# Attention chain on one core: merged head groups, and score shifts added by DVE

### What does this kernel compute?

```python
def _L0_conv_ref(x, ...):            # one head of 128 channels; L2 likewise
    xn = group_norm(x, gamma, beta)
    q, k, v = ...                    # 1x1 projections of xn
    attn = softmax(einsum('bnd,bmd->bnm', q, k) * scale)
    out = einsum('bnm,bmd->bnd', attn, v) @ Wp.T + bp
    return out + xn

def _L1_conv_ref(x, ...):            # 8 heads of 16 channels
    q, k, v = split_heads(...)       # of the group norm of x
    attn = softmax(einsum('bhqd,bhkd->bhqk', q, k))
    o = einsum('bhqk,bhkd->bhqd', attn, v)
    return o @ wp.T + bp + x

def _L3_conv_ref(x, ...):            # linear attention with normalized q and k
    ...
```

### Which lines change?

The negative maxima are no longer part of the accumulation in P_SC. Twice per image and layer a matmul writes them alone into P_SC, DVE copies them to f_shifts in SBUF, and for each of 16 score tiles DVE adds f_shifts to the three-matmul scores on their way to fp in SBUF; ScalarE's two exponentials read fp, the second in place. f_diag becomes one buffer. In block 1 eight small DMAs per image move the 16 value rows of each head of o1[1] into the unused rows of o1[0]; one division and one projection matmul per half then serve both groups. The spread constants, the semaphores and the merged weight wp1m (eight DMAs at the start) follow. All numbers of the template are other ones.

```diff
-PLACE = dict(h0=4.2, hp0=3.139, h1=111.45, hp1=2.884, ...
+PLACE = dict(h0=3.29, hp0=3.145, h1=111.61, hp1=2.861, ...
...
+            def o_move(b, h):
+                sp.wait_ge(sem.o_ev, b.at(PER.o_ev, 3 + h))
+                sp.wait_ge(sem.o_r, b.at(PER.o_r, 1))
+                for j in range(G1):
+                    sp.dma_start(o1[0][32 * j + DH:32 * (j + 1), half(h)],
+                                 o1[1][32 * j:32 * j + DH, half(h)]).then_inc(sem.o_mv[h], 16)
...
             def f_exp(b, u, layer):
-                act.wait_ge(f.sc, b.at(PER.f_sc, u + 1))
+                act.wait_ge(f.less, b.at(PER.f_less, u + 1))
...
-                act.activation(fp_hi[u % 2][:, :], P_SC[:, :], ACT.Exp,
+                act.activation(fp_hi[u % 2][:, :], fp[u % 2][:, :], ACT.Exp,
...
-                act.activation(fp[u % 2][:, :], P_SC[:, :], ACT.Exp,
+                act.activation(fp[u % 2][:, :], fp[u % 2][:, :], ACT.Exp,
...
+            def f_based(b, h, layer):
+                f = full(layer)
+                dve.wait_ge(f.base, b.at(PER.f_base, h + 1))
+                dve.tensor_copy(f_shifts[:, :], P_SC[:, :]).then_inc(f.based, 1)
+
+            def f_less(b, u, layer):
+                f = full(layer)
+                dve.wait_ge(f.sc, b.at(PER.f_sc, u + 1))
+                dve.wait_ge(f.based, b.at(PER.f_based, u // T + 1))
+                if u >= 2:
+                    dve.wait_ge(f.sum, b.at(PER.f_sum, sums_through(u - 2)))
+                    dve.wait_ge(f.plo, b.at(PER.f_plo, u - 1))
...
+                dve.tensor_tensor(fp[u % 2][:, :], P_SC[:, :], f_shifts[:, :], ALU.add)\
+                   .then_inc(f.less, 1)
...
-            def o_divide(b, g, h):
-                dve.wait_ge(sem.o_rb, b.at(PER.o_rb, 2 * g + h + 1))
-                dve.tensor_tensor(o1[g][:, half(h)], o1[g][:, half(h)], P_CHAIN[:, :], ALU.mult)\
+            def o_divide(b, h):
+                dve.wait_ge(sem.o_mv[h], b.at(PER.o_mv, PER.o_mv))
+                dve.wait_ge(sem.o_rb, b.at(PER.o_rb, h + 1))
+                dve.tensor_tensor(o1[0][:, half(h)], o1[0][:, half(h)], P_CHAIN[:, :], ALU.mult)\
                    .then_inc(sem.o_n, 1)
...
-                for g in range(2):
-                    last = mm(P_CHAIN[:, :], mat(("wp1a", "wp1b")[g]), o1[g][:, half(h)],
-                              start=g == 0, stop=g == 1)
-                last.then_inc(sem.o_pj, 1)
+                mm(P_CHAIN[:, :], wp1m[:, :], o1[0][:, half(h)]).then_inc(sem.o_pj, 1)
+
+            def f_base(b, h, layer):
+                f = full(layer)
+                pe.wait_ge(f.shift, b.at(PER.f_shift, h + 1))
+                if h:
+                    pe.wait_ge(f.less, b.at(PER.f_less, T))
...
+                mm(P_SC[:, :], ones_r[:, :], f_diag[:, :, :].rearrange("p t c -> p (t c)"))\
+                    .then_inc(f.base, 1)
 
             def f_scores(b, u, layer):
...
-                if u:
-                    pe.wait_ge(f.pexact, b.at(PER.f_pexact, u))
...
+                if kt:
+                    pe.wait_ge(f.less, b.at(PER.f_less, u))
+                else:
+                    pe.wait_ge(f.based, b.at(PER.f_based, h + 1))
...
-                mm(P_SC[:, :], k[1][:, tile(kt)], q[0][:, half(h)], start=False, stop=False)
-                if kt == 0:
-                    pe.wait_ge(f.shift, b.at(PER.f_shift, h + 1))
-                mm(P_SC[:, :], ones_r[:, :],
-                   f_diag[h][:, :, :].rearrange("p t c -> p (t c)"),
-                   start=False).then_inc(f.sc, 1)
+                mm(P_SC[:, :], k[1][:, tile(kt)], q[0][:, half(h)], start=False).then_inc(f.sc, 1)
```

More of the change, by code:

```diff
@@ L26 @@
 W3 = 2 * D3 + C
-SPREAD = 32 + 2 * G1
+SPREAD = 4 * G1
 FULL_ROW = {0: 64, 2: 96}
@@ L31 @@
 M_BREAK = 46
[L33 to L61, removed]
@@ L79 @@
[L79 to L86, removed]
+PLACE = dict(h0=3.29, hp0=3.145, h1=111.61, hp1=2.861, exp=-0.61, pv=4.25, out=5.93, ma=8.42,
+             map=2.449, mb=39.44, mbp=2.8, mc=62.15, mcp=2.378, md=105.76, mdp=2.234, me=125.29,
+             mep=2.43, read=0.3, turn1=109.77, turn0=209.72, stack0=36.62, stack1=98.72,
+             fgather0=-11.94, freturn0=-9.03, fgather2=82.64, freturn2=88.3, both=-1.25,
+             t_turn=1.05, t_neg=0.6, t_row=-99.64, sh2_0=54.6, sh0_0=116.17, sh2_1=80.03,
+             sh0_1=139.36, f2=60.27, f2p=5.156, f0=146.83, f0p=4.909, fexp=1.57, fpv=2.91,
+             fadd=3.81, fbase=-3.8, fcopy=-3.54, fless=1.05, fplo=2.37, fmove=6.45,
+             gather1=-99.67, recip1=4.36, return1=-76.65, spread10=8.92, divide10=9.62,
+             spread11=9.87, divide11=10.16, gather0=63.44, recip0=127.76, return0=64.01,
+             spread00=134.69, divide00=134.63, spread01=136.46, divide01=140.21, omv0=158.48,
+             omv1=106.63, proj0=11.18, resid0=10.71, fsum00=17.54, frow00=14.97, fsum20=142.36,
+             frow20=140.03, fvlo00=107.32, fvlo20=49.86, fspread00=42.92, fdiv00=42.37,
+             fspread20=155.56, fdiv20=156.08, fval20=38.83, fkeep20=38.91, fval00=103.43,
+             fkeep00=102.83, pval0=79.97, pkeep0=78.72, tturn0=195.82, tturned0=194.3,
+             tout0=199.22, tleave0=199.4, proj1=12.96, resid1=12.63, fsum01=21.06, frow01=20.1,
+             fsum21=146.3, frow21=145.77, fvlo01=143.19, fvlo21=62.61, fspread01=44.09,
+             fdiv01=48.91, fspread21=161.68, fdiv21=161.64, fval21=40.19, fkeep21=40.16,
+             fval01=109.85, fkeep01=106.44, pval1=82.34, pkeep1=81.19, tturn1=197.73,
+             tturned1=197.33, tout1=205.97, tleave1=209.26, fqk20=22.35, fhi20=23.21,
+             flo20=19.02, fqk00=88.91, fhi00=88.73, flo00=89.47, pqk0=68.0, phi0=67.71,
+             plo0=68.51, fqk21=32.34, fhi21=31.65, flo21=27.32, fqk01=92.26, fhi01=93.58,
+             flo01=94.82, pqk1=69.41, phi1=71.1, plo1=69.58, fqk22=34.95, fhi22=32.71,
+             flo22=33.06, fqk02=97.16, fhi02=95.65, flo02=98.07, pqk2=73.03, phi2=74.2,
+             plo2=79.92, fqk23=37.12, fhi23=35.14, flo23=49.8, fqk03=100.44, fhi03=97.51,
+             flo03=100.15, pqk3=77.04, phi3=76.18, plo3=80.55, tp0=169.95, tt0=170.04,
+             tp1=171.98, tt1=172.19, tp2=173.88, tt2=174.96, istat=17.95, iapply=19.32,
+             frecip0=29.77, pstat=55.83, pavg=59.97, pvar=60.09, papply=63.64, load=8.68,
+             gstat=69.13, gavg=82.61, gvar=83.73, gapply=84.29, frecip2=150.17, fout=160.58,
+             tnorms=176.75, tkeys=178.18, tmatrix=182.57, tkeep=182.74, tksum=185.83,
+             tscale=190.32, store=179.29)
@@ new lines @@
+HEAD_MOVE = [3.98, 1.81, 0.18, -2.55, -4.14, -5.73, -3.8, -4.06, 0.29, 1.16, 0.79, -0.66, -1.15,
[4 rows of a table added]
+MAX_MOVE = [2.26, 2.35, -0.0, 0.8, 0.8, -0.3, -1.01, -2.32, -2.13, -2.22, -2.07, -2.58, -3.05,
[4 rows of a table added]
+HEAD_SUM_MOVE = [-2.65, 2.11, 4.07, 3.22, -1.98, 2.38, 8.21, -2.97, 1.5, -1.9, 0.27, 1.66, -1.28,
+                 -2.37, -1.03, -1.61, 3.99, -1.61, 1.99, -0.65, 2.09, -0.08, -2.15, -0.92, 0.61,
+                 2.97, -1.12, -3.02, 2.56, 2.35, 0.9, 3.33]
+FULL_MAX_MOVE = {0: [-2.72, -1.7, -0.21, 1.44, -0.42, 1.65, 5.79, 5.38],
+                 2: [0.42, -0.79, -1.89, 5.64, 5.36, 4.56, 6.2, 5.92]}
@@ new lines @@
+FULL_MOVE = {0: [-2.99, -4.23, -4.45, -4.47, -1.35, -3.07, -3.36, -4.35, -2.32, 3.75, 2.41,
+                 -0.19, 2.78, 0.27, -1.9, -3.91],
+             2: [1.0, 0.44, 8.36, 6.69, 5.25, 6.12, 4.62, 1.95, 4.97, 3.37, 2.39, 3.98, 3.25,
+                 0.63, -0.7, -2.35]}
+FULL_SUM_MOVE = {0: [1.0, 2.09, 6.96, 3.04, 0.9, 0.97, -3.09, 2.0, 6.42, -2.32, 3.54, 3.3, -4.5,
+                     -4.21, -3.43, 1.02],
+                 2: [-0.06, -2.23, -0.89, -1.73, 2.06, -1.3, 2.38, 6.33, -0.32, 1.27, 4.28,
+                     -0.84, -1.08, 1.36, -1.15, -0.6]}
@@ L150 @@
     f_shift = 2
+    f_base = 2
+    f_based = 2
+    f_less = 2 * T
     f_sc = 2 * T
@@ L200 @@
     o_row = 4 * 16
-    o_rb = 4
-    o_n = 4
+    o_mv = 4 * 16
+    o_rb = 2
+    o_n = 2
     o_pj = 2
@@ L238, in __init__ @@
         self.shift = new(f"f{layer}_shift")
+        self.base = new(f"f{layer}_base")
+        self.based = new(f"f{layer}_based")
+        self.less = new(f"f{layer}_less")
         self.sc = new(f"f{layer}_sc")
@@ L309, in __init__ @@
         self.o_row = new("o_row")
+        self.o_mv = [new(f"o_mv{h}") for h in range(2)]
         self.o_rb = new("o_rb")
@@ L347, in heads_kernel @@
         const_bias = sb("const_bias", [C, 2])
-        lane_of = sb("lane_of", [C, G1])
-        zpad = sb("zpad", [C, SPREAD])
+        lane_of = sb("lane_of", [C, 2 * G1])
+        zpad = sb("zpad", [C, 2, SPREAD])
+        wp1m = sb("wp1m", [C, C])
         spread_r = sb("spread_r", [SPREAD, C], F32R)
@@ L380, in heads_kernel @@
         f_mx = {n: sb(f"f{n}mx", [C, T]) for n in (0, 2)}
-        f_diag = [sb(f"f_diag{h}", [C, T // 2, C], F32R) for h in range(2)]
+        f_diag = sb("f_diag", [C, T // 2, C], F32R)
+        f_shifts = sb("f_shifts", [C, HALF])
```

(144 more changed lines are left out.)

20 lines of the change are left out of this document (7 added, 13 removed), and 17 rows, old and new, of tables (HEAD_MOVE, MAX_MOVE).

### What does the profiler show before the change?

How to read it: one execution, slowest core, us unless ns; L and a number is a source line. 1 busy time by engine, 2 the same in 40 slices (tenths; PEclk the granted TensorE clock), 3 DMA queues, 4 the chain that set the end, 5 groups by cost and what they waited for, 6 DMA issues and landing times.

```text
span 6473.0 us, 80369 instructions
## 1 busy us (share of the span) xinstructions
PE 6135.6 (95%) x29648; PEld 2935.1 (45%) x29648; DVE 3980.8 (61%) x4659; ACT 4142.4 (64%) x5828; POOL 3434.3 (53%) x2738
## 2 busy tenths in 40 slices
PE   5789999999999999999999999999999999999986
PEld 2334444444444444444444444444444444444333
DVE  1566666666666666666666666666666666666541
ACT  2356666666666666666666666666666666666552
POOL 4236555555555555655555555555565555556333
PEclk7799999999999999999999999999999999999987
DMA  1011011011101101101101110110110110111000
GB/s 34 4 24 25 14 28 28 18 28 24 27 15 28 26 20 28 24 15 27 28 18 28 24 28 14 28 27 18 28 24 16 26 28 18 28 25 28 11 14 7
DMA packets 95783, 145.66 MB, mean 23 GB/s; under 512 B 60320, under 2 KB 62496, under 8 KB 95264
## 3 DMA queue, kind: packets, MB, share of 16 engines
q1 hardware_dynamic: 95392, 140.53, 9.9%
HBM read 18.07 MB, written 16.78 MB: 5 GB/s over the span
## 4 chain that ended last, share of the span: by engine, by line
PE 83%; DVE 9%; ACT 4%; issue 2%; POOL 1%; DMA 0%; SPq 0%; POOLq 0%; ACTq 0%; DVEq 0%
PE p_chain L1172 18%; PE p_sc L1172 16%; PE p_max L1172 15%; PE p_acc L1172 13%; PE p_full L1172 12%; PE p_head L1172 10%; DVE mx_half L1017 3%; DVE f2mx L1012 2%; ACT p L881 1%; ACT hx L765 1%; ACT fp L850 0%; ACT exact L785 0%; DVE f_num L1050 0%; DVE x L1081 0%; DVE f0mx L1012 0%
## 5 line engine op out<-in xcount | busy, mean ns | idle before, releaser
L1017 DVE TENSOR_REDUCE mx_half<-p_max 128x2 f32<-128x1024 f32 x2048 | 2508.5, 1225 | 1436.4 <-PE p_max L1172 1431.1
L881 ACT ACTIVATE p<-p_head 128x1024 f32<-128x1024 f32 x2048 | 2101.5, 1026 | 1131.4 <-PE p_head L1172 996.3
L708 POOL TENSOR_TENSOR fp_lo<-fp,fp_hi 128x512 fp32r<-128x512 f32 x1024 | 1315.1, 1284 | 1780.2 <-ACT fp L850 1773.7
L1172 PE MATMUL p_acc<-p,v 128*17 128x512 f32 x8192 | 1089.4, 611 | 0.1
L1172 PE MATMUL p_max<-ks,qs 63*128 63x512 f32 x4096 | 988.4, 479 | 69.8 <-DVE mx_half L1017 61.0
L1172 PE MATMUL p_head<-qs,ks 64*128 64x512 f32 x4096 | 971.4, 470 | 38.7 <-ACT p L881 37.9
L729 POOL TENSOR_TENSOR fsum<-fsum,fp 128x512 f32<-128x512 f32 x768 | 987.3, 1286 | 4.6
L840 ACT ACTIVATE fp_hi<-p_sc 128x512 fp32r<-128x512 f32 x1024 | 611.6, 597 | 583.9 <-PE p_sc L1172 429.6
L1172 PEld LDWEIGHTS p_head<-qs,ks 64*128 64x128 f32 x4096 | 388.4, 186 | 776.5 <-ACT p L881 428.4
L1172 PEld LDWEIGHTS p_max<-ks,qs 63*128 63x128 f32 x4096 | 387.1, 186 | 698.1 <-DVE mx_half L1017 462.1
L850 ACT ACTIVATE fp<-p_sc 128x512 f32<-128x512 f32 x1024 | 611.7, 597 | 1.2 <-POOL fsum L725 1.1
(11 more groups left out here) (184 smaller groups left out, 8431.9 us busy)
## 6 DMA issues: line engine op xcount, KB each, us to landing
qs<-cq_hi SPq DMA_DIRECT2D x128, 256.0 KB, 4.6
ks<-ck_hi SPq DMA_DIRECT2D x128, 256.0 KB, 4.6
x_in<-x_dram SPq DMA_DIRECT2D x32, 512.0 KB, 3.4
qs<-cq_lo SPq DMA_DIRECT2D x64, 256.0 KB, 4.4
ks<-ck_lo SPq DMA_DIRECT2D x64, 256.0 KB, 5.2
out_dram<-x SPq DMA_DIRECT2D x32, 512.0 KB, 2.8
zrow<-rz SPq DMA_DIRECT2D x128, 16.0 KB
cw<-packed_dram SPq DMA_DIRECT2D x1, 1178.0 KB, 5.4
```

Source lines behind the costliest of these rows:

```text
L708: pool.tensor_tensor(fp_lo[u % 2][:, :], fp[u % 2][:, :], f32(fp_hi[u % 2][:, :]), ALU.subtract).then_inc(f.plo, 1)
L881: act.activation(p1[slot][:, 2 * pr:2 * pr + 2, :], P_HEAD[:, :].rearrange("p (e n) -> p e n", e=2), ACT.Exp, scale=float(DH) ** -0.5).the ...
L1017: dve.reduce_max(mx_half[:, pr, :, t, kh], P_MAX[:, :].rearrange("p (e n) -> p e n", e=2), AX.X)\
L1172: return pe.matmul(dst, lhsT, rhs, start=start, stop=stop)
```

### How long did it take before?

| | |
|---|---|
| time, median of 3 | 6464.93 us |
| profiled execution: its time, its span | 6474.8 us, 6473.0 us |
| TensorE matmul busy | 6135.6 us, 95%, 29648 instructions |
| DVE busy | 3980.8 us, 61% |
| ScalarE busy | 4142.4 us, 64% |
| GpSimd busy | 3434.3 us, 53% |
| mean granted TensorE clock | 0.972 of full |
| chain that ended last | PE 83%, DVE 9%, ACT 4%, issue 2% |
| TensorE waits, longest in total | p_max for DVE mx_half 67.1 us; p_head for ACT 37.9 us; p_sc for ACT fp 25.1 us |

### What was expected?

TensorE was taken as the bound: some 245 us out of its stream gives 6220 us, and some 65 us charged for additions delaying reads of maxima gives 6285 us, range 6200 to 6430.

### What happened to the run time?

Faster: a run takes 2.3% less time than it did.

The kernel after took 6321.93 us (median of 4 runs, 6316.38 to 6327.2) against 6468.81 us of the kernel before (6464.25 to 6474.71): ratio 0.9773, 95% interval 0.9759 to 0.9786, 147 us faster. The profiled execution spans 6320.3 us.

What follows compares the result with a forecast made beforehand.

Steps and rivals of the forecast that it cites:

- TensorE is the bound and time taken out of its stream comes out of the whole: TensorE, busy 198.07 of 202.00 us, bounds the kernel; each microsecond removed there is saved unless a new wait replaces it.
- 1024 x 0.235 = 240: On TensorE, removing the 1024 matmuls that add negative maxima to the scores saves about 240 us.
- the projection's gain is about cancelled by the base matmuls: On TensorE, 128 added base matmuls about cancel the some 35 us saved by merging the output projection.
- up to 0.61: Output projection on TensorE: each of the 64 matmuls dropped by merging the groups was put at up to 0.61 us.
- The 64 spreading matmuls: On TensorE, merging the groups also drops 64 spreading matmuls; no time was given for them.
- some 35: Saving in us from dropping two of four output projection matmuls per image, 64 at up to 0.61 us.
- additions holding back DVE's order cost 65 us: Additions waiting for scores delay DVE's next read of maxima, then TensorE: 2 us per image, some 65 us.
- the division of the same shape: On DVE, the division with one PSUM operand takes 681 ns; used to size the added additions.
- not 23: DVE gains about 23 us of work per image from additions and copies, less divisions, reaching 153 of roughly 195.
- an image takes 202 us: A steady image was taken as 202.00 us long, with TensorE busy for 198.07 us of it.
- the estimate for the other side: If no addition overlaps a P_MAX refill, DVE needs 202 us per image, ending near 6520 us; slower: 0.13.
- its matmul term: The forecast's saving on TensorE from the 1024 removed matmuls, about 240 us.

### Why the forecast held, and which of its terms were off

**The cause of the gain.** TensorE's stream of matmuls bounds this kernel for the most part, and the change takes matmuls out of it. Left out of the kernel before with nothing in their place, the 1024 matmuls that add the negative maxima bring 138 us. In the kernel after, the matmuls that build the scores take 5.3 us less of TensorE per image (1024 matmuls out, 128 base matmuls, which write the maxima alone, in), the merged projection and spreading 2.2 us less; 3.1 us come back as longer distances around the matmuls that fill P_MAX and those that multiply by v (p_full), and an image falls from 191.1 to 186.8 us. By runs: with the head merge undone the kernel takes 6381.33 us, so the shift by DVE together with the new order brings 92 us and the merge another 59 (151 and not the measured 147, as the kernel before took 6472.93 us beside that run and 6468.81 beside the kernel after). The order alone is not the cause: the kernel before with nothing but the new order takes 7027.61 us. The forecast, 6285 us with 6200 to 6430 and faster at 0.82, held the 6321.93 us; it lay 37 us low.

**That TensorE is the bound and time taken out of its stream comes out of the whole: right in direction, too simple.** The bound is TensorE together with P_MAX, the one buffer that TensorE fills with scores and DVE reads row maxima from. With the fourth matmul left out of the kernel before, the time fell by 138 us, where 1024 x 0.235 = 240 had been put down: this was the mis-sized term. With the reads of maxima cut to an eighth and all matmuls kept, the kernel before falls by 181 us (6470.77 to 6289.62), so the reads held the kernel back on their own account (short reads also free DVE for its other work); with the fourth matmul then left out too, another 214.6 us go. The 77 us between 214.6 and 138 are what the waits for DVE's 1.22 us reads take back: between 2000 and 4000 us 22 of the 80 distances between two reads of an image are 1.81 to 1.90 us, and none is shorter; without the fourth matmul they are 23, and again none is shorter. The profile of the kernel before already had a sign of this. A matmul in mid-stream is shown as busy for 0.39 us while the next one starts 0.23 us after it, so TensorE's 95% hides short waits; but the weight loads ahead of P_MAX's matmuls had 462 us of idle time that DVE ended.

The Trainium skill, "TensorE: Matmul & The Clock Gate", section "Step-by-step: what each phase is for", says that weight loads are pulled ahead of matmuls in flight, so that the next tile's weights load while this one's matmul runs. The trace of the kernel before agrees inside a group, and shows the other case where the next group begins:

```profile
3004.19 0.19 PEld L1172 LDWEIGHTS p_sc<-f_diag,ones_r 128*128 128x128 f32 x1
...
3004.42 0.39 PE L1172 MATMUL p_sc<-f_diag,ones_r 128*128 128x512 f32 x1
3004.73 0.18 PEld L1172 LDWEIGHTS p_head<-qs,ks 64*128 64x128 f32 x2 [0.36 <-issue]
3004.73 0.50 PE L1172 MATMUL p_head<-qs,ks 64*128 64x512 f32 x2
```

The f_diag load runs 0.23 us ahead of its matmul. The load of the next group starts only with its matmul, and that matmul comes 0.31 us after the one before it; at most changes of group in this trace the distance is 0.31 to 0.43 us in place of 0.23.

**That the projection's gain is about cancelled by the base matmuls: right, with both sizes off.** One projection matmul shows as two rows of the profile, so it costs nearly 0.9 us of TensorE (3.56 us per image for four) and not up to 0.61. The 64 spreading matmuls that go were named without a price; they took 0.83 us per image, 27 us in all. The merge was worth 59 us by the run without it, where some 35 had been put down. The base matmuls cost 1.94 us per image, 62 us in all.

**That additions holding back DVE's order cost 65 us: right in kind and size.** With additions of an eighth the width the kernel takes 6272.31 us, 50 us less, while DVE's work falls by 476 us: nine tenths of what was cut had been hidden. An addition takes 684 ns, as the division of the same shape had promised, and the score matmuls wait for additions 15.1 us in the whole run. DVE's work rose by 18 us per image, not 23. What decides the cost of the additions is their place: with the old order under the new code, DVE stood idle for 1331.6 us ahead of them, TensorE waited 950 us for reads of maxima, and the time was 7899.3 us.

**That an image takes 202 us: wrong.** In mid-run an image took 191.1 us; 202 us is the whole time divided by 32 images. TensorE's share is the same in both stretches (98%), so the sum was not hurt. But the estimate for the other side (202 us per image if no addition overlaps a refill of P_MAX) took DVE's other work as 33 us, from a stretch that held 85 reads of maxima and not 80. Over 191 us that other work is 25 us, so by an estimate the same sum is 80 x 1.82 + 23 + 25 = 194 us against 191.1, slower by about 1.5%.

**Not foreseen: a new wait that the order brings.** Matmuls into P_CHAIN wait 86.6 us for ScalarE's exact copies, 25.3 before. The kernel before with nothing but the new order has the same waits (84.4 us), so they do not come from the additions.

**Open.** The single terms at their measured sizes (138 + 59 - 62 - 50) give 85 us, not 147. The 138 were measured in the old order, fitted to four matmuls. In the new order score groups give up 7.23 us per image, 231 us in all, nearly the full distance; P_MAX's matmuls follow only 7 of an image's 32 score groups there, 13 before. That some 60 us belong to the order's fit to the new code is therefore argued from the trace; no run isolates it, as neither order works under the other's code (7027.61 and 7899.3 us). So that the forecast came within 37 us is in part luck: its matmul term was some 100 us above what the old order gives, and the order's fit, which its sum did not have, made up for some 60 of them.

### What carries over to other kernels?

Price a matmul that leaves the stream by its distance to the next, then ask which group follows it: if that one waits for a single buffer whose reader is already at its shortest cycle, the time is only partly there. Idle time of the weight loader shows such waits when busy time does not, but not what they cost: with the short reads it fell by 433 us (462 to 29) and the time by 181. Work moved to an idle but in-order engine was nearly free where that engine would have waited anyway (50 us for a cut of 476 us of work) and cost far more at other places (7899.3 us), so a move and its order have to be judged together. Take the length of a period from a step that occurs once per period.

### What did the runs show of the hardware that was not expected?

Some small DVE instructions with two operands in SBUF last about as long as a GpSimd instruction that runs beside them. Timeline of the kernel before, DVE and GpSimd:

```profile
2131.14 1.28 POOL L708 TENSOR_TENSOR fp_lo<-fp,fp_hi 128x512 fp32r<-128x512 f32 x1
2131.20 1.36 DVE L1109 TENSOR_TENSOR ka<-tm,t_rn 128x128 f32<-128x128 f32 x1 [1.90 <-POOL t_rn L740]
2132.38 1.34 POOL L729 TENSOR_TENSOR fsum<-fsum,fp 128x512 f32<-128x512 f32 x1
2132.48 1.38 DVE L1112 TENSOR_TENSOR qa<-tm,t_rn 128x128 f32<-128x128 f32 x1
```

The kernel after, the same two instructions while GpSimd is idle:

```profile
2078.16 0.29 DVE L1158 TENSOR_TENSOR ka<-tm,t_rn 128x128 f32<-128x128 f32 x1
2078.37 0.29 DVE L1161 TENSOR_TENSOR qa<-tm,t_rn 128x128 f32<-128x128 f32 x1
...
2078.94 1.27 POOL L738 TENSOR_TENSOR fp_lo<-fp,fp_hi 128x512 fp32r<-128x512 f32 x1 [0.81 <-ACT fp L872]
```

Within the kernel before alone, 29 of the 32 ka instructions overlap a GpSimd instruction and average 1.37 us; the other 3 average 0.29. In the kernel after none of them overlaps one, and the mean is 292 ns. There another small instruction, g_ac, meets GpSimd in 29 of 32 images, and its mean goes from 220 to 1227 ns. The additions, with one operand in PSUM, average 684 ns both where GpSimd works beside them (790 of the 1024) and where it does not (234). The Trainium skill, "GPSIMD Engine Reference", lists GpSimd's SBUF interfaces as shared with VectorE, with contention for DVE instructions of two SBUF inputs (section "1. Specifications"); both traces agree.
